# Five expert walks with a fifth weight buffer, late weight chunks from a bf16 copy, constants moved behind the first input tile

**Profile.** The page is one execution under the profiler, slowest core; times in us unless marked ns, Lnnn a source line. Parts: engine busy times, 40 slices in busy tenths (PEclk is TensorE's granted clock), DMA queues, the critical chain, the costliest instruction groups (busy, mean ns, idle before and its releaser), DMA issues.

```text
span 2293.2 us, 35317 instructions; the slowest of 8 cores (2267.6 to 2293.2 us)
## 1 busy us (share of the span) xinstructions
PE 2192.5 (96%) x12832; PEld 1110.4 (48%) x13066; DVE 995.0 (43%) x1422; ACT 911.8 (40%) x1409; POOL 527.9 (23%) x389
## 2 busy tenths in 40 slices
PE   4799999999999999998999999999999999999998
PEld 2344444444444456565666654444444444444443
DVE  5777667855788822222222221332232314141504
ACT  4566778754655433333333333121313131303030
POOL 3555523230000022222222221111111112020202
PEclk9999999999999999999999999999999999999999
DMA  7876644456676776849364498723131314141312
GB/s 217 233 235 208 189 110 111 109 104 110 137 195 170 188 173 151 202 128 202 97 167 122 116 189 176 173 83 98 68 110 56 117 49 131 35 147 30 136 37 92
DMA packets 222234, 309.69 MB, mean 135 GB/s; under 512 B 122032, under 2 KB 130480, under 8 KB 218608
## 3 DMA queue, kind: packets, MB, share of 16 engines
q1 hardware_dynamic: 186720, 210.31, 30.3%
q0 software_dynamic: 34768, 97.07, 21.5%
q10 hardware_dynamic: 576, 0.05, 0.0%
HBM read 434.25 MB, written 96.21 MB: 231 GB/s over the span
## 4 chain that ended last, share of the span: by engine, by line
PE 88%; DMA 6%; DVE 3%; issue 2%; ACT 1%; POOL 0%; POOLq 0%; ACTq 0%; DVEq 0%; SPq 0%
PE ps L871 19%; PE ps L888 19%; PE ps L594 9%; PE ps L785 8%; PE ps L565 8%; PE ps L829 5%; PE ps L754 5%; PE ps L705 5%; PE ps L798 4%; PE ps L840 2%; DMA wrb<-wr,widx 2%; DMA yr_d<-yr 1%; PE ps L818 1%; DMA xg<-xn_d,tokid 1%; DVE bst L919 1%
## 5 line engine op out<-in xcount | busy, mean ns | idle before, releaser
L871 PE MATMUL ps<-h2t,fc 128*128 128x512 bf16 x2007 | 441.0, 379 | 2.4 <-DVE sh L1327 0.3
L888 PE MATMUL ps<-fc,ge 128*128 128x512 bf16 x2007 | 441.2, 379 | 2.2
L871 PEld LDWEIGHTS ps<-h2t,fc 128*128 128x128 bf16 x2048 | 200.4, 98 | 242.1 <-issue 0.7
L888 PEld LDWEIGHTS ps<-fc,ge 128*128 128x128 bf16 x2048 | 200.4, 98 | 241.6
L1628 ACT ACTIVATE ge<-ps,f1c 128x512 bf16<-128x512 f32 x256 | 175.8, 687 | 295.1 <-PE ps L871 295.1
L594 PE MATMUL ps<-fk,xr 128*128 128x512 bf16 x1001 | 231.2, 383 | 5.1 <-DVE fk L961 3.3
L565 PE MATMUL ps<-wk,xts 128*128 128x512 bf16 x964 | 226.6, 384 | 1.8 <-issue 0.4
L1707 POOL DMA_INDIRECT wrb<-wr,widx x79 | 79.1, 1002 | 522.1 <-PE ps L818 377.8
L1379 DVE SCALAR_TENSOR_TENSOR th<-th,acc 128x1024 f32<-128x1024 f32 x32 | 39.1, 1223 | 359.7 <-ACT th L1639 359.7
L1656 POOL TENSOR_TENSOR ksacc<-ksacc,fk 128x1024 f32<-128x1024 f32 x63 | 134.2, 2130 | 244.8 <-DVE fk L961 244.5
L1639 ACT ACTIVATE th<-acc 128x1024 f32<-128x1024 f32 x32 | 33.7, 1054 | 373.4 <-DVE acc L1372 373.4
(11 more groups left out here) (189 smaller groups left out, 2635.4 us busy)
## 6 DMA issues: line engine op xcount, KB each, us to landing
xb<-x SPq DMA_DIRECT2D x64, 512.0 KB, 4.6
yr_d<-yr SPq DMA_DIRECT2D x79, 256.0 KB, 4.8
xo<-x SPq DMA_DIRECT2D x32, 512.0 KB, 3.7
out<-xo SPq DMA_DIRECT2D x32, 512.0 KB, 2.6
xn_d<-xn SPq DMA_DIRECT2D x32, 256.0 KB, 5.5
xr_d<-xr SPq DMA_DIRECT2D x32, 256.0 KB, 5.6
xt_d<-xts SPq DMA_DIRECT2D x32, 256.0 KB, 5.5
xp_d<-xpb SPq DMA_DIRECT2D x32, 256.0 KB, 2.5
```

The costliest lines, as they stand in the source:

```text
L871: last = t.matmul(pb[m % 4], fc1[c].ap()[:, o * 128:o * 128 + 128], h2t.ap()[:, c * 512:(c + 1) * 512], start=c == 0, stop=c == 7)
L888: last = t.matmul(PS[2 + i % 2][:, h * 512:(h + 1) * 512], ge[k].ap()[:, q * 128:q * 128 + 128], fc2[k // 4].ap()[:, k % 4 * D + h * 512:k ...
```

**Timings so far.**

| what | us |
|---|---|
| median of 3 runs (2287.41 to 2351.88) | 2315.22 |
| the profiled execution | 2294.74 |
| its span, on core 6, the slowest | 2293.2 |
| shortest span, on core 4 | 2267.6 |
| PE busy in the span | 2192.5 (96%) |
| the chain of waits: PE | 88% |
| the chain of waits: DMA | 6% |
| the chain of waits: DVE | 3% |
| DMA busy share, 0 to 100 us | 0.79 |
| DMA busy share, 270 to 410 us | 0.46 |
| DMA busy share, 410 to 540 us | 0.65 |
| DMA busy share, 790 to 1000 us | 0.75 |

**Reference program.**

```python
xn = layernorm(x)                                  # x: (4, 8192, 1024)
h = layernorm(xn) * g1 + b1                        # the attention block, on xn
q, k, v = heads(h @ qkv_w.T); q = elu(q) + 1; k = elu(k) + 1
kv = sum_n k v^T                                   # linear attention, per head, over all 8192 tokens
a = (q @ kv) / (q . sum_n k + eps)
y = xn + a @ proj_w.T + proj_b
h = layernorm(y) * g2 + b2
s = y + gelu(h @ fc1_w.T + fc1_b) @ fc2_w.T + fc2_b     # 1024 -> 4096 -> 1024
# the expert block, on xn: a shared part, and 2 of 16 routed experts
sh = (silu(xn @ wg_s) * (xn @ wu_s)) @ wd_s
c = top-2 of softmax(xn @ router_w), scaled to sum 1
r = sum_e c[e] * (silu(xn @ wg_r[e]) * (xn @ wu_r[e])) @ wd_r[e]
out = x + s * silu(sh + r)
```

**Modification.**

- Routed tiles: 5 walks of 16 tiles, with a fifth weight buffer, where there were 4 walks of 20. Weights are issued four tiles ahead of their use, tokens before weights in each step. The first load of the fifth buffer waits until the last `y1` and `h2` tiles are stored; the shared down weights `wds` come after it, in two halves.
- MLP weights: chunks 2 to 7 of `fc1` are first copied within HBM to a bf16 tensor `f1_d`, in 24 pieces during tiles 33 to 56 of stage 1, by GpSimd's queue. In stage 3, SyncE's queue loads them from there. Chunks 0 and 1 are loaded and cast as before.
- Start: `g1` and `b1` become columns of `col`; `col` and `identb` are issued by SyncE right behind the first tile of `x`, no longer by ScalarE. VectorE makes `brep` after the first chunk of `wk`, no longer ahead of the statistics of tile 0; TensorE turns tile 1 and takes up its keys one chunk of `wk` later.
- `wv` is loaded in four pieces at tiles 16 to 22 of stage 1, no longer in one at tile 6.

```diff
-NW, WALK = 4, 20
+NW, WALK = 5, 16
...
-FC1_AT = [LAST_GU + 1 + 2 * k for k in range(4)]
+FC1_AT = [LAST_GU + 1 + 3 * k // 2 for k in range(5)]
+LAST_WALK4 = max(j for j in range(RT) if j % NW == 4)
...
-    d_col = din("c_col", [128, 8]); d_row = din("c_row", [128, NROW])
+    d_col = din("c_col", [128, 24]); d_row = din("c_row", [128, NROW])
...
+    f1_d = scratch("f1_d", [D, HID])
...
-    g1c = mem.alloc("g1c", [128, 8], F32); b1c = mem.alloc("b1c", [128, 8], F32)
...
+    col = mem.alloc("col", [128, 24], F32)
+    g1c, b1c = col.ap()[:, 8:16], col.ap()[:, 16:24]
...
-           at(120, 12).alloc("wrb2", [128, 6144], BF16), at(24, 12).alloc("wrb3", [128, 6144], BF16)]
+           at(120, 12).alloc("wrb2", [128, 6144], BF16), at(24, 12).alloc("wrb3", [128, 6144], BF16),
+           at(140, 12).alloc("wrb4", [128, 6144], BF16)]
...
-           for c, kb_ in enumerate((136, 144, 172, 180, 40, 48, 56, 64))]
+           for c, kb_ in enumerate((172, 180, 8, 40, 48, 56, 64, 144))]
...
-    M = at(8, 8); ge = [M.alloc(f"ge{o}", [128, 512], BF16) for o in range(8)]
+    M = at(136, 8); ge = [M.alloc(f"ge{o}", [128, 512], BF16) for o in range(8)]
...
         load_x(0)
+        e.dma_start(out=col.ap(), in_=d_col).then_inc(*count("col_load", "col", by=16))
+        e.dma_start(out=identb.ap(), in_=d_identb).then_inc(*count("identb_load", "identb", by=16))
         load_wk(0)
...
+        def load_fc1(c):
+            for k in range(4):
+                w.wait_ge("fc1_copied", NO + 24 - k)
+            e.dma_start(out=fc1[c].ap(), in_=f1_d[c * 128:(c + 1) * 128, :]).then_inc(
+                *count(f"fc1_load{c}", "fc1_loaded", c, by=16))
...
+            if j in FC1_AT:
+                w.wait_ge("gu", NG - 1, 7)
+                load_fc1(2 + FC1_AT.index(j))
+            if j == LAST_WALK4 + 2:
+                w.wait_ge("routed_down", LAST_WALK4, 1)
+                load_fc1(7)
...
-        w.wait_ge("small", 3)
+        w.wait_ge("identb")
         turn_tile(0)
         w.wait_ge("brep")
         w.wait_ge("xt", 0)
         for k in range(8):
-            if k == 2:
+            if k == 3:
                 turn_tile(1)
             w.wait_ge("wk", k)
...
-            if k >= 4:
+            if k >= 5:
                 w.wait_ge("xt", 1)
-                for kk in range(0 if k == 4 else k, k + 1):
+                for kk in range(0 if k == 5 else k, k + 1):
...
-        w.wait_ge("small", 3)
-        v.tensor_copy(b1b.ap(), b1c.ap()).then_inc(*count("dve"))
-        w.wait_own()
-        for k in range(8):
-            v.tensor_scalar(chunk_of(brep, k, 128), onesb.ap(), b1c.ap()[:, k:k + 1],
-                            None, op0=ALU.mult).then_inc(*count("dve"))
-        count.marks["brep",] = ("dve", count.now["dve"])
...
         stats(0)
         offsets(0)
+        w.wait_ge("col")
         for k in range(8):
+            if k == 1:
+                v.tensor_copy(b1b.ap(), b1c).then_inc(*count("dve"))
+                for c in range(8):
+                    v.tensor_scalar(chunk_of(brep, c, 128), onesb.ap(), b1c[:, c:c + 1],
+                                    None, op0=ALU.mult).then_inc(*count("dve"))
+                count.marks["brep",] = ("dve", count.now["dve"])
             if k == 2:
                 stats(1)
             if k == 3:
                 offsets(1)
...
-        for i, (dst, src) in enumerate([(col, d_col), (g1c, d_g1), (b1c, d_b1), (identb, d_identb)]):
-            s.dma_start(out=dst.ap(), in_=src).then_inc(*count("small", "small", i, by=16))
-        w.wait_ge("small", 3)
+        w.wait_ge("col")
         s.activation(lnv.ap()[:, 15:16], c_of(C_ONE), AF.Ln).then_inc(*count("act"))
...
-            if t == 6:
-                g.dma_start(out=_t3(wv.ap(), D), in_=_rows(wvT)).then_inc(
-                    *count("wv_load", "wv_loaded", by=16))
+            if 16 <= t < 24 and t % 2 == 0:
+                q = (t - 16) // 2
+                g.dma_start(out=_t3(wv.ap()[:, q * 2 * D:(q + 1) * 2 * D], D),
+                            in_=_rows(wvT)[:, 2 * q:2 * q + 2, :]).then_inc(
+                    *count(f"wv_load{q}", "wv_loaded", q, by=16))
+            if 0 <= t - NO - 1 < 24:
+                r = 256 + 32 * (t - NO - 1)
+                g.dma_start(out=f1_d[r:r + 32, :].rearrange("p (a c) -> (p a) c", a=4),
+                            in_=fc1T[r:r + 32, :].rearrange("p (a c) -> (p a) c", a=4)).then_inc(
+                    *count(f"fc1_copy{t % 4}", "fc1_copied", t, by=16))
...
-        g.dma_start(out=_t3(wdsb.ap(), D), in_=_rows(wds)).then_inc(
-            *count("wd_load", "wd_loaded", by=16))
-
         for j in range(RT):
+            if j + 4 < RT:
+                gather_tokens(j + 4)
             if j:
                 w.wait_ge("routed_down", j - 1, 1)
-                if j + 3 < RT:
-                    gather_weights(j + 3)
+            else:
+                for k in range(5):
+                    w.wait_ge("y1_stored", NO - 1 - k)
+                for k in range(5):
+                    w.wait_ge("h2_stored", NO - 1 - k)
             if j + 4 < RT:
-                gather_tokens(j + 4)
-            if j >= 8 and j % 8 == 0 and j // 8 - 1 < 4:
+                gather_weights(j + 4)
+            if 1 <= j < 3:
+                q = j - 1
+                g.dma_start(out=_t3(wdsb.ap()[:, q * 4 * D:(q + 1) * 4 * D], D),
+                            in_=_rows(wds)[:, 4 * q:4 * q + 4, :]).then_inc(
+                    *count(f"wd_load{q}", "wd_loaded", q, by=16))
+            if j >= 8 and j % 8 == 0 and j // 8 - 1 < 2:
                 c = j // 8 - 1
-                g.dma_start(out=fc1[c].ap(), in_=fc1T[c * 128:(c + 1) * 128, :]).then_inc(
-                    *count(f"fc1_load{c}", "fc1_loaded", c, by=16))
-            if j in FC1_AT:
-                w.wait_ge("gu", NG - 1, 7)
-                c = 4 + FC1_AT.index(j)
                 g.dma_start(out=fc1[c].ap(), in_=fc1T[c * 128:(c + 1) * 128, :]).then_inc(
                     *count(f"fc1_load{c}", "fc1_loaded", c, by=16))
 
```

More of the change, by code:

```diff
@@ L173, in write_program @@
     wgs = din("wgs", [D, D]); wus = din("wus", [D, D]); wds = din("wds", [D, D])
-    d_g1 = din("g1", [128, 8]); d_b1 = din("b1", [128, 8])
     d_g2 = din("g2", [128, 8]); d_b2 = din("b2", [128, 8])
@@ L195, in write_program @@
     mem = Mem(nc, (nc.sbuf_base + 63) // 64 * 64, nc.sbuf_top)
-    col = mem.alloc("col", [128, 8], F32)
+    col = mem.alloc("col", [128, 24], F32)
+    g1c, b1c = col.ap()[:, 8:16], col.ap()[:, 16:24]
     identb = mem.alloc("identb", [128, 128], BF16)
@@ L652, in tensor @@
             if i == BV_AT:
-                w.wait_ge("wv_loaded")
+                for q in range(4):
+                    w.wait_ge("wv_loaded", q)
                 w.wait_ge("logit_read", NO - 1)
@@ L794, in down @@
             w.wait_ge("mid", g, 7)
-            w.wait_ge("wd_loaded")
+            w.wait_ge("wd_loaded", 0)
+            w.wait_ge("wd_loaded", 1)
             for h in range(2):
@@ L971, in gather_cross @@
                     w.wait_ge("wkr", 7)
-                v.tensor_scalar(dst, ktx_bank(n)[:, :], g1c.ap()[:, b:b + 1], None,
+                v.tensor_scalar(dst, ktx_bank(n)[:, :], g1c[:, b:b + 1], None,
                                 op0=ALU.mult).then_inc(*count("dve", "cross_read", n))
@@ L975, in gather_cross @@
                 w.wait_ge("cross_read", n - 8)
-                v.scalar_tensor_tensor(dst, ktx_bank(n)[:, :], g1c.ap()[:, b:b + 1], dst,
+                v.scalar_tensor_tensor(dst, ktx_bank(n)[:, :], g1c[:, b:b + 1], dst,
                                        op0=ALU.mult, op1=ALU.add).then_inc(*count("dve", "cross_read", n))
@@ L980, in gather_cross @@
                 w.wait_ge("normed", NT - 1)
-                v.scalar_tensor_tensor(chunk_of(xtk, b, D), ktx_bank(n)[:, :], g1c.ap()[:, b:b + 1], dst,
+                v.scalar_tensor_tensor(chunk_of(xtk, b, D), ktx_bank(n)[:, :], g1c[:, b:b + 1], dst,
                                        op0=ALU.mult, op1=ALU.add).then_inc(*count("dve", "cross_read", n))
@@ L1193, in vector @@
             w.wait_ge("wk_loaded", k)
-            v.tensor_scalar(chunk_of(wk, k, D), chunk_of(wkf, k, D), g1c.ap()[:, k:k + 1], None,
+            v.tensor_scalar(chunk_of(wk, k, D), chunk_of(wkf, k, D), g1c[:, k:k + 1], None,
                             op0=ALU.mult).then_inc(*count("dve", "wk", k))
@@ L1220, in vector @@
         for k in range(4):
-            v.tensor_scalar(chunk_of(wq, k, D), chunk_of(wq, k, D), g1c.ap()[:, k:k + 1], None,
+            v.tensor_scalar(chunk_of(wq, k, D), chunk_of(wq, k, D), g1c[:, k:k + 1], None,
                             op0=ALU.mult).then_inc(*count("dve", "wq_scaled", k))
@@ L1827, in _host_layout @@
     wr[:, :, 4096:6144] = wd_r.reshape(16, 2, 128, 1024).transpose(0, 2, 1, 3).reshape(16, 128, 2048)
-    c_col = np.zeros((128, 8), np.float32)
+    c_col = np.zeros((128, 24), np.float32)
+    c_col[:, 8:16] = col(arr("L0_attn_norm1_g"))
```

(2 more changed lines are left out.)

**Outcome.** Faster: a run takes 1.1% less time than it did.

| | before | changed |
|---|---|---|
| median of 5 runs, us | 2315.22 | 2275.61 |
| fastest run, us | 2287.41 | 2267.20 |
| profiled execution, us | 2294.74 | 2275.61 |
| its span (slowest core 6 in both), us | 2293.2 | 2274.1 |

The ratio is 0.9887, with a 95% interval of 0.9845 to 0.9929: about 26 us less (16 to 36). In the profiled execution of the changed kernel, the granted clock of cores 6 and 7 is 0.81 from 80 to 200 us, which makes their stage 1 some 21 us longer than on the other six. In the two other executions compared, these cores end at 2252.5 to 2257.1 us, and core 5 is the slowest, at 2265.7 and 2266.8.

A forecast was written before the change was run, and what follows sets the result against it. TensorE, busy for 96% of the span, was taken to bound the kernel, so only idle time could go. The sum 3 + 10 - 1 = 12 us off the profiled 2294.7 gave 2283 us, range 2260 to 2318.

The forecast's parts named there:

- the fifth walk: Routed stage, core 6: a fourth tile of lead takes most of TensorE's 13.7 us wait for gathered weights; 10 us counted.
- the four terms: Start 3 us gained, routed stage 10 us gained, fc1 copies nothing, last fc1 chunk perhaps 1 us lost.
- the row that I gave to the start: TensorE's waits for a normalized tile, longest 20.8 us, read as idle time at the kernel's start.
- The start: Kernel start: constants behind tile 0 of x and brep out of the way let tiles land sooner; about 3 us gained.
- the chunks of `wk` behind two more issues, and VectorE's pace: Start of stage 1: these pace the following tiles, so only about 3 us of the gain is kept.
- The wait for the first gathered tokens: Routed stage, core 6: TensorE's 3.6 us wait for the first gathered tokens stays.
- The copies: fc1 bf16 copies: no wait for fc1 among those shown, so they save only traffic; nothing counted.
- The last chunk: Last fc1 chunk: loaded about three tiles before use, against 19.7 us for a chunk now; perhaps 1 us lost.
- The slowest core: Fastest core ends 25 us ahead of core 6, so the timed slowest core can gain this much and little more.
- The other side: Stage 1: copies slow transposes to 19.7 us, overrunning slack in 24 tiles, some 75 us, about 2360 us; slower: chance 0.04.

**Why the prediction was right, and where it was not.**

The forecast was 2283 us, from a sum of 12 us of gain; the measured gain is about 26 us (ratio 0.9887). The direction was right, and the time fell within the range, but by the width of the range, 58 us, more than by its reasons: 10 of the 12 us were to come from the fifth walk, which gave none on the slowest core. None of the four terms was met, and one was missing.

**The main cause.** The gain has three parts, each measured by taking out or putting in that part: the start, 8 us (with it put back the first key matmul of the steady loop starts at 43.3 to 47.0 us and not at 36.0 to 38.1, and the median is 2277.9 us); the load of `wv`, moved from tile 6 to tiles 16 to 22 of stage 1 and cut in four, 10 us (with it put back, the rest of stage 1 takes 491.2 to 496.0 us and not 482.3 to 484.3); and the bf16 copies of `fc1`, about 9 us (alone in the kernel before they give a ratio of 0.9959, 0.9928 to 0.9989, so 3 to 17 us). The sum is 27 us, beside the measured 26. With an interval that wide, so close a match is in part chance; that the fifth walk isn't needed for it is shown by the changed kernel with four walks, at 2266.2 and 2277.1 us.

**Missing: `wv`.** The prediction said not a word of the load of `wv`, 4 MB of f32 in one piece at tile 6, moved to tiles 16 to 22 in four. It was the largest term. While it was in flight, TensorE was busy for 29 of the 40 us from 80 to 120 on core 3, and its granted clock fell to 0.91; after the move it was busy for 40 of 40 at 1.00. What it waited for was a store of 256 KB from the single buffer `xpb`, landed in 2.5 us in the median and there in 10.46: GpSimd could not overwrite `xpb`, nor ScalarE the tile that GpSimd still had to read. With the load in one piece at tile 16, the rest of stage 1 took 486.9 us in the mean, between the 493.7 of one piece at tile 6 and the 483.8 of four pieces: about 7 us are the later moment and 3 the cut, by one run. Part of the cost stood in the row that I gave to the start: the waits for a normalized tile were 39.9 us in ten places, of which I read only the longest, 20.8 us. After the change the same line shows 23.6 us in ten, with 9.3 as the longest: of the 16 us that left it, 11.5 are the start, and the rest lies among the short waits.

**The start: 3 us forecast, 8 measured.** The step that failed is that the chunks of `wk` behind two more issues, and VectorE's pace, would eat most of the gain. The two issues take 0.4 us each. The first turn of a tile came 11 us sooner (9.3 against 20.8 us on core 6), the steady loop 8 us. A small step failed as well: I took `brep`, the spread bias, to be out of the way, but TensorE now waits 1.7 to 3.3 us for it on cores 0 to 5, and it still stands in the chain with 1.54 us; this may account for most of the 3 us between the 11 and the 8. VectorE paces the first tiles, but that pace moved with its start: the 8 us were still there at the first query matmul and at the end.

**The fifth walk: 10 us forecast, none found on the slowest core.** The step that failed is that a fifth buffer and a fourth tile of lead would take away the 13.7 us that TensorE waits for weights on core 6, and that the slowest core would gain by it. I took that wait for a lack of lead. With four walks and the rest of the change, they are 4.8 us, and two runs took 2266.2 and 2277.1 us against 2267.2, 2268.3 and 2275.6 with five. The copies take two loads of f32 chunks out of the middle of the stage, which share GpSimd's queue with the weights; whether it is their traffic, their place in the queue or neither that made weights late wasn't tried apart. The fifth walk does take the waits in mid stage away (12.9 us for weights on core 7 before, 6.2 with four walks and the rest of the change, none with five). But at the stage's start GpSimd's queue stands still until the last `h2` is stored, and the fifth load of weights and then the shared down weights go ahead of a gather of tokens. The wait for the first gathered tokens, 3.6 us on core 6, was to stay. It left core 6; on core 5, where it was 1.6 us, it grew to 6.8 (4.4 with four walks), and on core 4 from 4.2 to 7.4 (3.3). TensorE on core 5 was busy for 40.41 of the 50 us from 825 to 875, at a granted clock of 0.90. That core took 596.8 us for the stage, 585.8 before and 587.3 with four walks, and now sets the kernel's time where no clock is lowered. The buffer, the order and the place of `wds` were put back only together.

**The copies: nothing forecast, 9 us measured.** The argument was that no wait for `fc1` stands in the trace. True, and beside the point: it was others that waited, the stores of `yr` and `sh`, and behind them ScalarE and TensorE. The step that failed is to take a transfer that nothing waits for as one that costs nothing. Without the copies, and with six chunks of f32 loaded late, TensorE on core 4 waits 21.4 us near the end of the routed stage, and the kernel takes 2293.0 us. The Trainium skill, in DMA: Bandwidth & Descriptors, section "SWDGE vs HWDGE vs iDMA", says that a DMA which casts can only be issued by GpSimd, and that one software queue is allocated. The trace agrees with what follows from it: the casting chunks share GpSimd's queue with the gathers and took 19.7 us in the median to land on core 6, while the bf16 chunks, which SyncE may issue, took 8.0 us there (5.8 to 14.9 on others).

**The last chunk: 1 us of loss forecast, none measured.** The first matmul of the MLP waits 0.3 us on core 6, before and after, and for VectorE.

**The slowest core.** I held that the slowest core could gain the 25 us by which the fastest was ahead, and little more. This bound holds only where a gain evens the cores out. Here the fastest core gained too: the shortest span went from 2267.6 to 2245.4 us.

**The other side**, 24 transposes delayed past their slack by the copies for 2360 us, did not come. They took 5.2 us in the median and not 2.7 (3.1 to 3.5 without the copies), well inside a slack of two tiles (14 us), and with the copies alone stage 1 was as long as before.

**What stays open** is the worth of the fifth walk. By the ends of the cores it gains 12 us or more on core 7 and costs 7 to 10 us on core 5, and two runs of the kernel with four walks are too few to tell a difference of a few us. The erratic late wait of core 7 with four walks (its end at 2268.4 to 2296.0 us over six runs with the copies alone) was not explained. Of the copies' 9 us, it is open how much is the bf16 source, how much the other queue, and how much that two chunks no longer come in mid stage.

**What to carry to other kernels.**

A large load that nothing needed soon cost 10 us here while the pipeline was filling, and 3 us ten tiles later (one run), measured against the same load in four pieces there: put such a load behind the filling phase, and cut it up. Look for its cost not in waits for the load but in waits for small stores with a single buffer, issued in the same stretch. Read a line of waits by place (how many, where, the longest) before the sum is given to one cause; and a wait that isn't in the trace does not show that its transfer costs nothing, since others may queue behind it.

**What the runs showed of the hardware.**

- Stores of 256 KB that land in 2.5 us in the median took 8.7 to 11.5 us beside one load of 4 MB (8 cores of the kernel before); the same `wv` landed in 5.3 to 8.9 us a piece in four pieces, and in 20.7 to 27.7 us in one (cores 0, 3 and 6). The Trainium skill, in DMA: Bandwidth & Descriptors, section "Queues, rings and completion order", says that each DMA engine takes turns between its queues, a packet at a time. The trace is in line with this: on core 0 a store issued at 85.8 us, 3 us behind the load, landed after 8.75 us, 11 us ahead of the load. No run here shows the turns themselves.
- A casting copy within HBM, 512 KB of f32 read and 256 KB of bf16 written, landed in 4.8 us: 24 of them beside full matmuls moved no milestone of stage 1 by more than 1.2 us in the mean.
- The granted clock of a single pair of cores can be lowered: cores 6 and 7 had 0.81 from 80 to 200 us while cores 4 and 5, of the same die, had 1.00.
